# The first net's masked products turned by DMA as 16-bit halves, in place of TensorE transposes

### Which function is being tuned?

```python
xn = _layernorm(x)                                     # x: (4, 512, 1024)
# first net ("a"), I = 2752
s = silu(einsum('bsh,ih->bsi', xn, w_gate))
_, idx = top_k(-abs(s), I // 2)                        # per token: the half with the smallest |s|
s = s with those set to 0
s = s * einsum('bsh,ih->bsi', xn, w_up)                # the masked products
s = einsum('bsi,hi->bsh', s, w_down)
# second net ("b"), same sizes, no mask
y = (silu(xn @ W_gate.T) * (xn @ W_up.T)) @ W_down.T
out = x + s * silu(y)
```

### Which lines change?

TensorE turns nothing of `prods` any more. Per group, VectorE copies the low 16 bits and ScalarE the high 16 bits of each 32-bit product into a packed buffer (`words`, in the space of the search keys); SyncE issues one transposing DMA of 128 x 2048 16-bit words into `turned_words` (in the space of `hid_a_hi`), on the queue of the weight loads; VectorE and ScalarE then put the halves together again in `hid_raw`, out of which `hid_a_hi` and `hid_a_lo` are made as before, now from SBUF and not from PSUM. The slots of the six groups go from tiles 105, 106, 112, 115, 118, 121 to 103, 107, 111, 115, 119, 122, and the joining stands three tiles behind each.

```diff
-TURN_SLOT = [AD0 - LAST - 1, AD0 - LAST] + [AD0 + LAST + 3 * g for g in range(TURNS - 2)]
+TURN_SLOT = [AD0 - 6 + 4 * g for g in range(TURNS - 1)] + [AD0 + 13]
+JOIN_SLOT = [m + 3 for m in TURN_SLOT]
...
+        turned_words = at("turned_words", [NJ * TB * 2], U16, hid_a_hi_at)
+        group_words = SLAB_TILES * TB * 2
+        words = [at(f"words{n}", [group_words], U16, key_at + 2 * n * group_words) for n in range(2)]
+        raw_at = key_at + 4 * group_words
+        hid_raw = [at(f"hid_raw{n}", [SLAB_TILES, TB], F32, raw_at + 2 * n * group_words) for n in range(2)]
...
+        def half_of_prods(g, h):
+            c, n = slab_chunks(g), group_width(g)
+            got = prods[:, c, :, :].bitcast(U16).rearrange("p c t (f h) -> p t c f h", h=2)[:, :, :, :, h]
+            return words[g % 2][:, h * n:(h + 1) * n].rearrange("p (t c f) -> p t c f", t=NT, f=P), got
+
+        def half_of_raw(g, h):
+            c, n = slab_chunks(g), group_width(g)
+            begin = c.start * TB * 2 + h * n
+            put = hid_raw[g % 2][:, 0:c.stop - c.start, :].bitcast(U16).rearrange("p c (t f h) -> p t c f h", t=NT, h=2)[:, :, :, :, h]
+            return put, turned_words[:, begin:begin + n].rearrange("p (t c f) -> p t c f", t=NT, f=P)
...
         # sync, for m in range(TILES)
+                if m - RING in TURN_SLOT:
+                    g = TURN_SLOT.index(m - RING)
+                    begin, n = slab_chunks(g).start * TB * 2, 2 * group_width(g)
+                    sp.wait_ge(low_split, g + 1)
+                    sp.wait_ge(high_split, g + 1)
+                    sp.dma_start_transpose(turned_words[:, begin:begin + n].rearrange("p (b n) -> p b n", n=P),
+                                           words[g % 2][:, 0:n]).then_inc(turned[g % 2], 16)
                 if m >= RING:
                     sp.wait_ge(tiles_done, m - RING + 1)
...
         # tensor
-            def turn(g):
-                if g == 0:
-                    pe.wait_ge(masked, 2 * NT)
-                if g >= 2:
-                    pe.wait_ge(hid_a_split, g if g > 2 else 1)
-                c = slab_chunks(g)
-                for n in range(c.stop - c.start):
-                    for t in range(NT):
-                        at_col = n % 2 * TB + t * P
-                        ins = pe.transpose(ps[:, turn_bank(g) + n // 2, at_col:at_col + P], prods[:, c.start + n, t, :], ident[:, :])
-                ins.then_inc(turned, 1)
...
         # scalar
+            def split_high_words(g):
+                act.wait_ge(masked, 2 * NT)
+                if g >= 2:
+                    act.wait_ge(turned[g % 2], 16 * (g // 2))
+                put, got = half_of_prods(g, 1)
+                act.activation(put, got, ACT.Copy).then_inc(high_split, 1)
+
+            def join_high_words(g):
+                act.wait_ge(turned[g % 2], 16 * (g // 2 + 1))
+                if g >= 2:
+                    act.wait_ge(hid_a_split, g - 1)
+                put, got = half_of_raw(g, 1)
+                act.activation(put, got, ACT.Copy).then_inc(high_joined, 1)
...
                 for g in range(TURNS):
-                    if m == TURN_SLOT[g] + 1:
+                    if m == TURN_SLOT[g]:
+                        split_high_words(g)
+                    if m == JOIN_SLOT[g]:
+                        join_high_words(g)
                         hid_a_hi_group(g)
...
         # vector: split_low_words and join_low_words, the same with tensor_copy and the low halves
                 for g in range(TURNS):
-                    if m == TURN_SLOT[g] + 2:
+                    if m == TURN_SLOT[g]:
+                        split_low_words(g)
+                    if m == JOIN_SLOT[g]:
+                        join_low_words(g)
+                    if m == JOIN_SLOT[g] + 1:
                         hid_a_lo_group(g)
```

More of the change, by code:

```diff
@@ L9 @@
 I16 = mybir.dt.int16
+U16 = mybir.dt.uint16
 U8 = mybir.dt.uint8
@@ L125, in part_end @@
     return B0 + 2 * part_chunks(part).stop if part < PARTS - 1 else BD0
-def turn_bank(g):
-    return 2 if g == 1 else 0
 def slot(m):
@@ L204, in build @@
         hid_a_lo = at("hid_a_lo", [NJ, TB], F32R, prods_at)
-        hid_a_hi = at("hid_a_hi", [NJ, TB], F32R, take(NJ * TB * 4))
+        hid_a_hi_at = take(NJ * TB * 4)
+        hid_a_hi = at("hid_a_hi", [NJ, TB], F32R, hid_a_hi_at)
+        turned_words = at("turned_words", [NJ * TB * 2], U16, hid_a_hi_at)
[3 more added lines that the diff above has]
+        hid_raw = [at(f"hid_raw{n}", [SLAB_TILES, TB], F32, raw_at + 2 * n * group_words) for n in range(2)]
         hid_b_at = take(NJ * TB * 4)
@@ L299, in build @@
         masked = sem("masked")
-        turned = sem("turned")
+        low_split = sem("low_split")
+        high_split = sem("high_split")
+        turned = [sem(f"turned{n}") for n in range(2)]
+        low_joined = sem("low_joined")
+        high_joined = sem("high_joined")
         hid_a_split = sem("hid_a_split")
@@ L316, in rounded, with group_width @@
                 engine.wait_ge(hi_act, m)
+        def group_width(g):
+            c = slab_chunks(g)
+            return (c.stop - c.start) * P * NT
+        def half_of_prods(g, h):
[7 more added lines that the diff above has]
+            return put, turned_words[:, begin:begin + n].rearrange("p (t c f) -> p t c f", t=NT, f=P)
         block = ctx.enter_context(nc.Block())
@@ L527, in _ @@
             for c in range(NJ - LAST):
-                if BD0 + c in TURN_SLOT:
-                    turn(TURN_SLOT.index(BD0 + c))
                 weights(BD0 + c)
@@ L534, in _ @@
                 ins.then_inc(tiles_done, 1)
-            turn(TURN_SLOT.index(AD0 - LAST))
             for c in range(NJ - LAST, NJ):
@@ L555, in _ @@
                         pe.wait_ge(hid_a_split, c // SLAB_TILES + 1)
-                    if t == NT - 1 and c == 0:
-                        pe.wait_ge(hid_a_split, 2)
                     for piece in OUT_PIECES[2 * t:2 + 3 * t]:
@@ L562, in _ @@
             for c in range(LAST, NJ - LAST):
-                if AD0 + c in TURN_SLOT:
-                    turn(TURN_SLOT.index(AD0 + c))
                 weights(AD0 + c)
@@ L630, in hid_b_hi_part @@
                     act.activation(hid_b_hi[0:TAIL, c, :], hid_b_raw[0:TAIL, c, :], ACT.Copy).then_inc(hid_b_high, 1)
+            def split_high_words(g):
[10 more added lines that the diff above has]
+                act.activation(put, got, ACT.Copy).then_inc(high_joined, 1)
             def hid_a_hi_group(g):
-                act.wait_ge(turned, g + 1)
-                b0 = turn_bank(g)
+                act.wait_ge(low_joined, g + 1)
+                act.wait_ge(high_joined, g + 1)
+                raw = hid_raw[g % 2]
                 if g < NS:
-                    act.activation(hid_a_hi[:, slab_chunks(g), :].rearrange("p c n -> p (c n)"),
-                                   ps[:, b0:b0 + 2, :].rearrange("p b n -> p (b n)"), ACT.Copy).then_inc(hid_a_high, 1)
-                else:
-                    act.activation(hid_a_hi[:, NJ - 2, :], ps[:, b0, 0:TB], ACT.Copy)
-                    act.activation(hid_a_lo[:, NJ - 1, :], ps[:, b0, TB:2 * TB], ACT.Copy)
-                    act.activation(hid_a_hi[0:TAIL, NJ - 1, :], ps[0:TAIL, b0, TB:2 * TB], ACT.Copy).then_inc(hid_a_high, 1)
+                    act.activation(hid_a_hi[:, slab_chunks(g), :], raw[:, :, :], ACT.Copy).then_inc(hid_a_high, 1)
+                else:
+                    act.activation(hid_a_hi[:, NJ - 2, :], raw[:, 0, :], ACT.Copy)
+                    act.activation(hid_a_lo[:, NJ - 1, :], raw[:, 1, :], ACT.Copy)
+                    act.activation(hid_a_hi[0:TAIL, NJ - 1, :], raw[0:TAIL, 1, :], ACT.Copy).then_inc(hid_a_high, 1)
             def count(n):
@@ L851, in hid_a_lo_group, with split_low_words, join_low_words @@
                 dve.wait_ge(hid_a_high, g + 1)
-                b0 = turn_bank(g)
+                raw = hid_raw[g % 2]
                 if g < NS:
-                    dve.tensor_tensor(hid_a_lo[:, slab_chunks(g), :].rearrange("p c n -> p (c n)"),
-                                      ps[:, b0:b0 + 2, :].rearrange("p b n -> p (b n)"),
-                                      hid_a_hi[:, slab_chunks(g), :].bitcast(F32).rearrange("p c n -> p (c n)"),
+                    dve.tensor_tensor(hid_a_lo[:, slab_chunks(g), :], raw[:, :, :], hid_a_hi[:, slab_chunks(g), :].bitcast(F32),
                                       ALU.subtract).then_inc(hid_a_split, 1)
                 else:
-                    dve.tensor_tensor(hid_a_lo[:, NJ - 2, :], ps[:, b0, 0:TB], hid_a_hi[:, NJ - 2, :].bitcast(F32), ALU.subtract)
-                    dve.tensor_tensor(hid_a_hi[TAIL:P, NJ - 1, :], ps[TAIL:P, b0, TB:2 * TB], hid_a_lo[TAIL:P, NJ - 1, :].bitcast(F32),
+                    dve.tensor_tensor(hid_a_lo[:, NJ - 2, :], raw[:, 0, :], hid_a_hi[:, NJ - 2, :].bitcast(F32), ALU.subtract)
```

(13 more changed lines are left out.)

### What did one profiled run look like?

How to read it: one execution, slowest core, us unless ns; L and a number is a source line. 1 busy time by engine, 2 the same in 40 slices (tenths; PEclk the granted TensorE clock), 3 DMA queues, 4 the chain that set the end, 5 groups by cost and what they waited for, 6 DMA issues and landing times.

```text
span 377.2 us, 5571 instructions; the slowest of 8 cores (375.5 to 377.2 us)
## 1 busy us (share of the span) xinstructions
PE 369.6 (98%) x2251; PEld 330.5 (88%) x2251; DVE 254.7 (68%) x384; ACT 251.1 (67%) x254; POOL 255.0 (68%) x110
## 2 busy tenths in 40 slices
PE   7899999999999999999999999999999999999996
PEld 7688888988888899999999999998888878888885
DVE  5697443068999999998889789682799451526203
ACT  3684454468996988997998998678953554544400
POOL 0398542697976959879868979876899625425404
PEclk9899999999999999999999999999999999999999
DMA  7975655676666656666566756565666635655303
GB/s 197 325 236 189 205 158 166 200 230 208 182 207 182 193 191 187 203 188 205 179 210 181 208 175 213 178 202 188 193 197 189 200 114 185 245 175 175 115 2 111
DMA packets 20762, 70.62 MB, mean 187 GB/s; under 512 B 2304, under 2 KB 3584, under 8 KB 20736
## 3 DMA queue, kind: packets, MB, share of 16 engines
q1 hardware_dynamic: 20736, 70.26, 59.5%
HBM read 69.21 MB, written 1.05 MB: 186 GB/s over the span
## 4 chain that ended last, share of the span: by engine, by line
PE 96%; DMA 2%; DVE 0%; SPq 0%; ACT 0%; issue 0%
PE ps L472 10%; PE ps L470 10%; PE ps L471 10%; PE ps L511 10%; PE ps L512 10%; PE ps L513 10%; PE ps L455 9%; PE ps L454 9%; PE ps L456 9%; PE ps L389 3%; DMA w_raw<-w_ag 2%; PE ps L485 1%; PE ps L515 0%; SPq L332 0%; PE ps L375 0%; PE ps L522 0%
## 5 line engine op out<-in xcount | busy, mean ns | idle before, releaser
L730 POOL TENSOR_TENSOR w_lo<-w_raw,w_hi 128x1024 fp32r<-128x1024 f32 (+1 forms) x101 | 250.4, 2502 | 107.3 <-ACT w_hi L587 95.3
L587 ACT ACTIVATE w_hi<-w_raw 128x1024 fp32r<-128x1024 f32 (+1 forms) x130 | 133.8, 1048 | 50.8 <-DMA w_raw<-wd_a 22.6
L879 DVE TENSOR_SCALAR_CACHE_REDUCE below<-keys,cand 128x2752 uint8<-128x2752 f32 x31 | 95.2, 3070 | 0.0
L470 PE MATMUL ps<-xnT,w_hi 128*128 128x256 f32 x344 | 95.0, 276 | 0.0
L471 PE MATMUL ps<-xnT,w_hi 128*128 128x256 f32 x344 | 95.0, 276 | 0.0
L472 PE MATMUL ps<-xnT,w_lo 128*128 128x256 f32 x344 | 94.9, 276 | 0.0
L647 ACT ACTIVATE signs<-keys,cand 128x2752 bf16<-128x2752 f32 x31 | 80.0, 2580 | 6.2 <-DVE cand L890 6.0
L794 DVE TENSOR_TENSOR w_lo<-w_raw,w_hi 128x1024 fp32r<-128x1024 f32 (+1 forms) x30 | 56.2, 1884 | 18.2 <-ACT w_hi L587 17.9
L471 PEld LDWEIGHTS ps<-xnT,w_hi 128*128 128x128 f32 x344 | 64.6, 188 | 0.0
L472 PEld LDWEIGHTS ps<-xnT,w_lo 128*128 128x128 f32 x344 | 64.6, 188 | 0.0
L470 PEld LDWEIGHTS ps<-xnT,w_hi 128*128 128x128 f32 x344 | 64.6, 188 | 0.0
(11 more groups left out here) (111 smaller groups left out, 373.8 us busy)
## 6 DMA issues: line engine op xcount, KB each, us to landing
w_raw<-w_b SPq DMA_DIRECT2D x43, 512.0 KB, 4.3
w_raw<-wd_b SPq DMA_DIRECT2D x22, 512.0 KB, 4.3
w_raw<-wd_a SPq DMA_DIRECT2D x22, 512.0 KB, 3.6
w_raw<-w_ag SPq DMA_DIRECT2D x20, 512.0 KB, 5.0
w_raw<-w_au SPq DMA_DIRECT2D x20, 512.0 KB, 4.3
x_res<-x SPq DMA_DIRECT2D x4, 256.0 KB, 4.8
w_raw<-w_ag_rest SPq DMA_DIRECT2D x4, 192.0 KB, 2.4
w_raw<-w_au_rest SPq DMA_DIRECT2D x4, 192.0 KB, 2.5
```

Source lines behind the costliest of these rows:

```text
L470: pe.matmul(dst, hi, xnT[:, 0, k, :], start=(k == 0), stop=False)
L587: act.activation(w_hi[q][:, 0:w], w_raw[q][:, 0:w], ACT.Copy).then_inc(hi_act, 1)
L730: pool.tensor_tensor(w_lo[q][:, 0:w], w_raw[q][:, 0:w], w_hi[q][:, 0:w].bitcast(F32), ALU.subtract).then_inc(lo_pool, 1)
L879: dve.tensor_scalar(below[:, :], keys[:, DVE_T, :], cand_f[:, DVE_T:DVE_T + 1], 0.0, ALU.is_lt, ALU.add, accum_out=counts[:, DVE_T:DVE_T + ...
```

### How fast was the old version?

| | before |
|---|---|
| median of 3 runs | 378.96 us (378.73 to 380.34) |
| the profiled execution, time / span of its slowest core | 379.14 us / 377.2 us |
| spans of the eight cores | 375.5 to 377.2 us |
| TensorE matmul busy | 369.6 us, 98% |
| TensorE in the chain that ended last | 96% |
| VectorE / ScalarE / GpSimd busy | 68% / 67% / 68% |
| 16 DMA engines, share of the span | 59.5% |

### Did it help?

The edit saved 1.0% of the run time.

The changed kernel takes 375.35 us (374.89 to 375.78, four runs), the kernel before 378.85 (378.23 to 380.34, four runs): ratio 0.9896, 95% interval 0.9873 to 0.9919, so 3.1 to 4.8 us less, with 3.9 the likeliest (0.0104 of 378.85); the two medians themselves are 3.5 apart. The profiled execution has a span of 373.1 us where it was 377.2.

A forecast was written before the change was run, and what follows sets the result against it. TensorE, busy throughout from 295 to 360 us at a granted clock of 1.00, was taken as the bound. 379.0 less 4.8 for 44 transposes gives 374.2, plus 0.8 for waits of loads: 375.0 us, range 373.3 to 389.

The forecast's parts named there:

- The price of a transpose: On TensorE at the turns: eight transposes delay the following matmul by 0.88 us, so all 44 cost 4.8 us.
- the new copies on VectorE and ScalarE: Two more copies a group on each engine lie beside TensorE's path, with some 9 of 20 us free.
- The estimate of 1 to 1.3 us for each: Time estimated for each of the two added copies a group on VectorE and on ScalarE.
- the transfers fit: Six transposing transfers fit the DMA engines' free time, 295 to 360 us, up to about three times a plain transfer's price.
- The limit given: DMA engine time free for each of six transfers from 295 to 360 us: 5.4 us.
- the sum behind it: DMA engines free for 10.2, 8.4 and 13.8 us in three stretches from 295 to 360 us, 32 in all.
- The 0.8 us set aside: Added to the forecast for some waits of the weight loads behind the transposing transfers.
- 374.2: Kernel time in us if all transposes come back: 379.0 less 4.8, before anything added for late loads.
- The rival: Transfers at 8 us need 48 where 32 are free; TensorE starves, about 390 us; chance of over 0.5% slower 0.32.

### Why was the prediction right, and which of its steps missed?

It forecast 375.0 us, 4.0 less than before, and 375.35 was measured, with a ratio of 0.9896 (0.9873 to 0.9919), 3.9 us less (3.5 by the medians). That it came so close is in part luck, as the fourth point says.

The main cause of the measured outcome is TensorE's 44 transposes. It is the engine that sets the time, 98% busy at full clock, and they took 4.8 us of it. With the transposes alone left out of the kernel before, the time fell to 374.36 us, ratio 0.9873, that is by 4.8 us. With as many put back into the changed kernel, the time was 379.25, ratio 1.000 (0.9978 to 1.0022) to the kernel before. In the timeline of every core, the stretch with 16 of them shrank from 60.70 us to 58.93 wherever nothing waited.

- The price of a transpose was taken from the shift of the matmul behind it (0.88 us for eight), not from the duration of 0.27 us that the profile gives for one. 44 times 0.27 would have been 12 us, two and a half times the truth: matmuls overlap, and only the step from start to start is the price. This step held: by it 16 cost 1.76 us, and the stretch of every core that did not wait shrank by 1.77.
- That the new copies on VectorE and ScalarE cost nothing held as far as their work goes: with all of them in, and TensorE's load as before, the time did not change. The estimate of 1 to 1.3 us for each held for ScalarE (1.06 and 1.39) and missed for VectorE's joining copy, which took 1.75 to 2.34 us in 39 of 40 full groups.
- That the transfers fit held, but with less room than the price of a plain 512 KB, 1.67 us of the engines, suggested. One transfer took 3.3 us, twice the plain one. The limit given was 5.4 us free for each, "up to about three times the price of a plain transfer". Issued twice, a pair took 6.6 us on the slowest core, which is over that limit, and the kernel took 383.57 us, ratio 1.0103. So the limit is not refuted, and where between 3.3 and 6.6 us it lies is open. But the sum behind it was incomplete. By it the pairs lack 4 us (36.4 where 32.4 were free), and the kernel lost 7 to 8 against the changed one. The free time is a mean, while a pair goes as one block in front of the loads in the one queue, and ScalarE stood 6.0 us for the tile behind it. The sum also has no term for SyncE, which issues nothing else for up to 4.4 us at a transfer.
- The 0.8 us set aside was for late loads, and this step missed: no wait of TensorE for a weight tile shows in the changed part of the profiled execution. Another wait of about that size came, which the prediction did not have. On three of eight cores TensorE lost 1.0 to 1.3 us because ScalarE, which had stood for the first transfer and then caught up, came late with the silu that frees the output banks. That the sizes agree is luck. Whether this wait is what keeps the time at 375.35 and not at 374.2 is open. With the silu one tile earlier the stretch lost 0.3 us or less on all cores, and the time stayed at 375.79 us, ratio 0.9904 (0.9877 to 0.9930). The intervals of 0.9896 and of 0.9873 without transposes overlap, so even the difference of 0.9 us between them is not settled.
- The rival, a transfer that costs the engines 8 us and a kernel of 390, did not come: 3.3 us. That transfers which take too much make the loads late and ScalarE and TensorE wait is real, as issuing each twice showed (383.57 us).

### What carries over to other kernels?

Where TensorE is busy from end to end, each transpose taken off it comes back at its step from start to start, as long as what replaces it stays in the slack of the other engines and of the queue. Before a transfer goes into the queue of the weight loads, ask not only for the mean free time but for how long the issuing engine is held, how long the loads behind it stand, and which engine, working in order, waits at its landing and what that engine owes TensorE next. When the time is the slowest core's, compare stages core by core: a gain of 1 us in a stage may not show in the time where the cores' starts lie 3 us apart.

### What did the runs show of the hardware?

Most of the spread of the cores comes from the first 25 us. Two cores of the kernel without transposes, in stretches of five us (busy time of TensorE, its weight loads, VectorE, ScalarE and GpSimd, granted clock, DMA share, GB/s), first core 4, then core 2:

```profile
10.00:15.00 5.00, 2.31 (x7) 1.73 (x8) 2.77 (x7) 2.28 (x4) 0.43 (x1) 0.85 0.99 354
15.00:20.00 5.00, 5.00 (x25) 4.45 (x24) 2.86 (x5) 3.43 (x5) 3.16 (x2) 0.81 0.96 307
```

```profile
10.00:15.00 5.00, 4.80 (x27) 3.96 (x27) 4.20 (x9) 4.13 (x6) 2.97 (x2) 1.00 1.02 349
15.00:20.00 5.00, 5.00 (x24) 4.12 (x23) 4.37 (x3) 4.33 (x6) 4.79 (x2) 1.00 0.99 293
```

Core 4 waited 2.8 us in one piece for the first weight tile, and the clock was then granted at 0.85 and 0.81, that is, part of the time at 1.2 and not 2.4 GHz. Core 2 waited at most 0.4 us at a time, apart from the 1.5 us at the very start that all cores have, and kept 1.00. (A DMA share of 1.02 says that the packets' durations add up to more than the time of 16 engines, so these shares are rough.) Core 4 started its 101st matmul at 25.61 us, core 2 at 21.22, and they began the second net's down product at 250.69 and 246.37, with the same 225.1 us between. With every transfer issued twice, TensorE's wait of 5.0 us for ScalarE's silu had the same sequel, on its slowest core:

```profile
305.00:310.00 5.00, 2.58 (x12) 1.80 (x10) 1.16 (x1) 2.25 (x3) 0.00 (x0) 1.00 0.77 295
310.00:315.00 5.00, 2.39 (x6) 1.91 (x7) 0.77 (x3) 5.00 (x6) 2.85 (x2) 0.67 0.93 191
315.00:320.00 5.00, 5.00 (x16) 3.97 (x15) 5.00 (x4) 1.74 (x2) 2.25 (x1) 0.64 0.87 231
320.00:325.00 5.00, 5.00 (x32) 4.43 (x32) 1.30 (x2) 3.03 (x4) 1.26 (x1) 1.00 0.53 145
```

A wait of that length costs more than itself: the matmuls behind it run slower until the clock is back. In that kernel the granted clock fell, in some stretch of five us, to between 0.50 and 0.78 on the six cores that waited 2.8 to 5.0 us for the silu, and on the two that waited 1.0 and 1.7 it stayed at 1.00 from 300 to 325 us. With single transfers the waits of 0.8 to 1.1 us for the silu had no such sequel either; the clock stayed at 1.00. The Trainium skill's page "TensorE: Matmul & The Clock Gate", Part 1, says that a clock gate follows how busy the engine has been; these rows agree.

VectorE's copy that puts the low halves into `hid_raw`, 1,024 16-bit elements per partition, took 0.77 us once and 2.0 to 2.3 us in the other four full groups on the slowest core after the change. The first two of these copies, then GpSimd's subtractions beside them:

```profile
301.69 0.77 DVE L908 COPY hid_raw<-turned_words 128x1024 uint16<-128x1024 uint16 x1 [7.32 <-DMA turned_words<-words]
...
313.30 2.03 DVE L908 COPY hid_raw<-turned_words 128x1024 uint16<-128x1024 uint16 x1 [6.07 <-DMA turned_words<-words]
```

```profile
299.45 2.39 POOL L763 TENSOR_TENSOR w_lo<-w_raw,w_hi 128x1024 fp32r<-128x1024 f32 x1 [2.42 <-ACT w_hi L601]
...
312.31 2.40 POOL L763 TENSOR_TENSOR w_lo<-w_raw,w_hi 128x1024 fp32r<-128x1024 f32 x1 [2.78 <-ACT w_hi L601]
```

ScalarE's join ran beside both. GpSimd's subtraction ended at 301.84 in the first pair and at 314.71 in the second, and the copies ended at 302.46 and 315.33: both 0.62 us later. The same holds on all eight cores. Each of the 40 full-size copies began while GpSimd subtracted, and ended 0.61 to 0.64 us after GpSimd did. So the copy does not run slower beside GpSimd: it waits until GpSimd is done and then takes about 0.62 us. The other way round it is GpSimd that waits. With every transfer issued twice, three copies began 0.12 to 0.20 us before a subtraction and took 0.75 or 0.76 us, and that subtraction took 2.8 us and not 2.4. The half-size copy of the last group took 0.46 to 0.48 us on the four cores where no subtraction ran beside it, and ended 0.32 or 0.33 us after the subtraction on the other four. What this wait costs the kernel, no run here tested.
